# Constant rows of the attention stacks set once in SBUF, maxima in an array of their own, loops written out

### Which function is being tuned?

```python
x = x + 0.5 * ffn(layernorm(x))
x = x + attn(layernorm(x))
x = x + 0.5 * ffn(layernorm(x))

def ffn(x):            # 8 routed experts of 64 hidden units, top 2 by router; 2 shared experts
    gates = softmax(top2(x @ router_w + router_b))
    routed = sum_e gates[e] * ((silu(x @ w1[e]) * (x @ w3[e])) @ w2[e])
    return routed + sum_s (silu(x @ sw1[s]) * (x @ sw3[s])) @ sw2[s]

def attn(x):           # 16 heads of 8, causal, 1024 positions
    q, k, v = split(x @ w_qkv)
    q, k = rotate(q, cos, sin), rotate(k, cos, sin)
    return softmax(causal(q @ k.T / sqrt(8))) @ v @ w_o
```

### What does the change do?

The stacks' constant rows are no longer stored to DRAM for each batch. GpSimd fills `qst` with zeros and `kst` with ones once, at the end of the step of tile 0, and every load of a stack brings only the 24 changing rows of each of the four heads, in four transfers for each of the two stacks. The maxima have an array `m_d` in DRAM, zeroed by four small stores, and a ninth transfer loads their four rows. The loops that every run executes are written out in the program, and counts that came from registers are constants; the `If` blocks for the maxima keep their loops. The same edits of `count = ...` in functions that are left out below are of this one kind.

```diff
@@ -62,6 +62,8 @@
 BEFORE = ATT_TILES - RING
 TOP = 5
 
+STACK_IN = 16 * 9
+
 
 
 
...
@@ -125,6 +127,7 @@
         v_d = nc.dram_tensor("v_d", [ROUNDS, P, KB * 4 * 32], F32)
         o_d = nc.dram_tensor("o_d", [BATCH, P, SEQ], F32)
         l_d = nc.dram_tensor("l_d", [BATCH, P, SEQ], F32)
+        m_d = nc.dram_tensor("m_d", [BATCH, SETS, 4, SEQ], F32)
         g_d = nc.dram_tensor("g_d", [2, EXPERTS, TILE], F32)
 
 
...
@@ -188,7 +191,7 @@
         gb = ffn[:, 0:2 * ROUTED, :].rearrange("p (a c) t -> p a c t", a=2)
         hb = ffn[:, 2 * ROUTED:3 * ROUTED, :]
         hg = ffn[:, 3 * ROUTED:3 * ROUTED + CHUNKS, :]
-        mrow, ones = sb("mrow", [P, P]), sb("ones", [P, P])
+        mrow = sb("mrow", [P, P])
         mrT = sb("mrT", [32, P], F32R)
         ident_b, mask_b = sb("ident_b", [P, P], BF16), sb("mask_b", [P, P], BF16)
 
...
@@ -278,30 +281,23 @@
 
         def heads_in(eng, t, p, b):
 
-            count = eng.compute_val((b + 1) * (128 * SETS))
-            eng.wait_ge(consts_ready, 1)
+            count = (b + 1) * (128 * SETS)
             eng.wait_ge(o_out, count)
             if counted(t):
-                count = eng.compute_val(t)
-                eng.wait_ge(consts_ready, 1)
+                count = t
                 eng.wait_ge(o_norm, count)
             eng.dma_start(oc[:, :], o_d[b, :, p * TILE:(p + 1) * TILE]).then_inc(o_in, 16)
             eng.dma_start(lc[:, :], l_d[b, :, p * TILE:(p + 1) * TILE]).then_inc(o_in, 16)
 
         block = ctx.enter_context(nc.Block())
 
-        def tile_steps(eng, step):
+        def tile_steps(step):
 
 
             def peeled(t):
                 step(t, t // 2, t % 2, lambda k: 0 <= t + k < TILES)
 
-            for t in range(-2, 2):
-                peeled(t)
-            with eng.Fori(0, (TILES - 4) // 2) as i:
-                step(i * 2 + 2, i + 1, 0, lambda k: True)
-                step(i * 2 + 3, i + 1, 1, lambda k: True)
-            for t in range(TILES - 2, TILES + 2):
+            for t in range(-2, TILES + 2):
                 peeled(t)
 
 
...
@@ -328,14 +324,11 @@
             sp.dma_start(xs[:, KB:, :], x_t[:, KB:, :]).then_inc(xr_in, 16)
             sp.wait_ge(zero_rows_ready, 1)
             for b in range(BATCH):
-                for stack, row in ((qs_d, mrow), (ks_d, ones)):
-                    sp.dma_start(stacked(stack, b, 3).rearrange("h d (a q) -> h d a q", q=P),
-                                 row[:, :].unsqueeze(1).to_broadcast([P, KB, P])).then_inc(zero_rows_out, 16)
+                sp.dma_start(m_d[b].rearrange("s g (a q) -> (s g a) q", q=P), mrow[:, :]).then_inc(zero_rows_out, 16)
 
             def gates_out(S, t, p, reused):
 
-                count = sp.compute_val(t + 1)
-                sp.wait_ge(consts_ready, 1)
+                count = t + 1
                 sp.wait_ge(S.gT, count)
                 if reused:
                     sp.wait_ge(S.gated, ROUTED * (t - 1))
...
@@ -368,8 +361,13 @@
 
             def stack_in(b, s, p, done):
 
-                sp.dma_start(qst[:, p, :].bitcast(F32), qs_d[b, s]).then_inc(done, 16)
-                sp.dma_start(kst[:, p, :].bitcast(F32), ks_d[b, s]).then_inc(done, 16)
+                for stack, src in ((qst, qs_d), (kst, ks_d)):
+                    for g in range(4):
+                        sp.dma_start(stack[32 * g:32 * g + 24, p, :].bitcast(F32),
+                                     src[b, s, 32 * g:32 * g + 24, :]).then_inc(done, 16)
+
+            def maxima_in(b, s, p, done):
+                sp.dma_start(qst[24:P:32, p, :].bitcast(F32), m_d[b, s]).then_inc(done, 16)
 
             def values_in(b, s, p):
                 sp.dma_start(vv[:, p].rearrange("p k g c -> p (k g c)"), v_d[b * SETS + s]).then_inc(v_in[p], 16)
...
@@ -380,9 +378,11 @@
                 for kind in range(2):
                     sp.wait_ge(rot_out[kind], 48 * (TILES - 2))
                 sp.wait_ge(v_out, 16 * SETS * (TILES - 2))
-                sp.wait_ge(zero_rows_out, 32 * BATCH)
+                sp.wait_ge(zero_rows_out, 16 * BATCH)
+                sp.wait_ge(stacks_clear, 2)
                 for p in range(2):
                     stack_in(0, p, p, att_in[p])
+                    maxima_in(0, p, p, att_in[p])
                 for p in range(2):
                     values_in(0, p, p)
 
...
@@ -419,37 +419,35 @@
 
                 for p in range(2):
                     stack_in(0, p, p, m_in)
+                    maxima_in(0, p, p, m_in)
             for kind in range(2):
                 sp.wait_ge(rot_out[kind], 48 * TILES)
             sp.wait_ge(v_out, 16 * SETS * TILES)
 
 
             def round_in(b, s, n):
-                count = sp.compute_val((n + 1) * ATT_TILES)
-                sp.wait_ge(consts_ready, 1)
+                count = (n + 1) * ATT_TILES
                 sp.wait_ge(s_ready, count)
                 stack_in(b, s, s % 2, att_in[s % 2])
-                count = sp.compute_val(round_done(n))
-                sp.wait_ge(consts_ready, 1)
+                maxima_in(b, s, s % 2, att_in[s % 2])
+                count = round_done(n)
                 sp.wait_ge(probs_free, count)
                 values_in(b, s, s % 2)
 
             def sums_out(b, s, n):
-                count = sp.compute_val(2 * n + 4)
-                sp.wait_ge(consts_ready, 1)
+                count = 2 * n + 4
                 sp.wait_ge(o_copied, count)
                 for g in range(4):
                     sp.dma_start(o_d[b, 32 * s + 8 * g:32 * s + 8 * g + 8, :], oT[32 * g:32 * g + 8, :]).then_inc(o_out, 16)
 
             def inverses_out(b, s, n):
-                count = sp.compute_val(n + 1)
-                sp.wait_ge(consts_ready, 1)
+                count = n + 1
...
@@ -524,7 +522,6 @@
 
 
                 pool.memset(vst[:, :, :, :, DH:32], 1.0).then_inc(v_clear, 1)
-                pool.memset(ones[:, :], 1.0)
                 pool.memset(mrow[:, :], 0.0).then_inc(zero_rows_ready, 1)
                 pool.memset(ident_b[:, :], 0.0)
                 link(pool.memset(mask_b[:, :], 0.0))
...
@@ -574,8 +570,7 @@
 
             def gated(S, t, p, c):
 
-                count = pool.compute_val(t * CHUNKS + (c + 1))
-                pool.wait_ge(consts_ready, 1)
+                count = t * CHUNKS + (c + 1)
                 pool.wait_ge(S.h, count)
                 if c == 0:
                     pool.wait_ge(S.g_in[p], (t - p + 2) * 16)
...
@@ -653,10 +644,12 @@
                 if there(0) and not there(-1):
                     projection_weights_low()
 
+                    pool.memset(qst[:, :, :].bitcast(F32), 0.0).then_inc(stacks_clear, 1)
+                    pool.memset(kst[:, :, :].bitcast(F32), 1.0).then_inc(stacks_clear, 1)
+
             def heads(t):
 
-                count = pool.compute_val((t + 1) * 32)
-                pool.wait_ge(consts_ready, 1)
...
@@ -702,7 +694,7 @@
                     for u in range(2):
                         mask(base, c, u)
 
-            with pool.Fori(0, ROUNDS // 2 - 1) as i:
+            for i in range(ROUNDS // 2 - 1):
                 for u in range(2):
                     masks(i * (2 * ATT_TILES) + u * ATT_TILES, DIAGONAL)
             masks((ROUNDS - 2) * ATT_TILES, DIAGONAL)
...
@@ -861,7 +853,7 @@
                     act.mul(mrT[:, :], ps[0:32, 4, 0:P], -1.0).then_inc(m_neg, 1)
 
 
-            with act.Fori(0, ROUNDS // 2) as i:
+            for i in range(ROUNDS // 2):
                 for u in range(2):
                     for k in range(ATT_TILES):
                         w = i * (2 * ATT_TILES) + (u * ATT_TILES + k)
...
@@ -934,8 +924,7 @@
                 dve.wait_ge(S.logits, t + 1)
                 dve.tensor_tensor(lg[:, :, :], psF.rearrange("p (j e) -> p j e", j=SUB)[:, :, 0:EXPERTS],
                                   rb[:, :].unsqueeze(1).to_broadcast([P, SUB, EXPERTS]), ALU.add).then_inc(S.top, 1)
-                count = dve.compute_val(t * TOP + 1)
-                dve.wait_ge(consts_ready, 1)
+                count = t * TOP + 1
                 dve.wait_ge(S.top, count)
                 for j in range(SUB):
...
@@ -1470,15 +1457,15 @@
                         scores(base + k, k, p, k)
                     elif more:
                         if k == ATT_TILES:
-                            pe.wait_ge(att_in[1 - p], (i + p) * 32 + 32)
+                            pe.wait_ge(att_in[1 - p], (i + p) * STACK_IN + STACK_IN)
                         scores(base + k, k, 1 - p, k - ATT_TILES)
                     if k in SUMMED_AFTER:
                         values(base, n, p, SUMMED_AFTER[k])
 
-            pe.wait_ge(att_in[0], 32)
+            pe.wait_ge(att_in[0], STACK_IN)
             for k in range(AHEAD):
                 scores(k, k, 0, k)
-            with pe.Fori(0, ROUNDS // 2 - 1) as i:
+            for i in range(ROUNDS // 2 - 1):
                 for u in range(2):
                     round_of(i * (2 * ATT_TILES) + u * ATT_TILES, i * 2 + u, u, True, i)
```

(60 more changed lines are left out.)

### What does the profiler show before the change?

The page is one execution under the profiler, slowest core; times in us unless marked ns, Lnnn a source line. Parts: engine busy times, 40 slices in busy tenths (PEclk is TensorE's granted clock), DMA queues, the critical chain, the costliest instruction groups (busy, mean ns, idle before and its releaser), DMA issues.

```text
span 625.6 us, 13005 instructions
## 1 busy us (share of the span) xinstructions
PE 541.3 (87%) x3890; PEld 332.0 (53%) x3890; DVE 405.7 (65%) x813; ACT 404.7 (65%) x618; POOL 296.0 (47%) x452
## 2 busy tenths in 40 slices
PE   3446988988977599999999999999999778988995
PEld 2345767876866333333333333333333567777885
DVE  5819898899864505555555555555556779888873
ACT  3317445345533399999999999999998333333421
POOL 6126468568846233333333333333335345555543
PEclk9959989999988789999999999999999989999998
DMA  8932365575748913333333333333332334453442
GB/s 227 258 68 69 70 194 162 138 210 173 199 140 276 364 63 98 110 114 115 116 117 117 117 117 117 113 101 102 112 86 51 96 81 118 127 114 106 103 106 52
DMA packets 50674, 81.64 MB, mean 131 GB/s; under 512 B 7504, under 2 KB 22224, under 8 KB 50640
## 3 DMA queue, kind: packets, MB, share of 16 engines
q1 hardware_dynamic: 48912, 78.09, 44.0%
q10 hardware_dynamic: 1728, 3.15, 1.5%
HBM read 49.50 MB, written 31.72 MB: 130 GB/s over the span
## 4 chain that ended last, share of the span: by engine, by line
PE 46%; DMA 12%; DVE 3%; POOL 2%; issue 2%; ACT 1%; SPq 1%; ACTq 0%; POOLq 0%; DVEq 0%
PE ps L1451 22%; PE ps L1432 18%; DMA pr<-g_d 9%; PE ps L1306 3%; DMA g_d<-gT 2%; POOL pr L584 2%; DVE half L1182 1%; PE ps L1254 1%; PE ps L1255 1%; PE ps L1259 1%; SPq L345 1%; DMA rot<-l_d 1%; DVE half L1015 0%; ACT pr L870 0%; ACT gT L761 0%
## 5 line engine op out<-in xcount | busy, mean ns | idle before, releaser
L870 ACT ACTIVATE pr<-ps 128x1024 f32<-128x1024 f32 x288 | 264.3, 1539 | 3.4 <-PE ps L1432 3.4
L696 POOL TENSOR_SCALAR_AFFINE_SELECT pr<-pr 128x256 f32<-128x256 f32 (+1 forms) x224 | 98.1, 455 | 160.8 <-ACT pr L870 160.6
L1451 PE MATMUL ps<-pr,vv 128*32 128x512 f32 (+3 forms) x1536 | 154.5, 498 | 1.6 <-POOL pr L696 1.6
L1432 PE MATMUL ps<-qst,kst 32*128 32x512 f32 (+2 forms) x768 | 131.2, 429 | 3.1 <-issue 2.2
L1432 PEld LDWEIGHTS ps<-qst,kst 32*128 32x128 f32 x768 | 64.2, 186 | 120.9 <-ACT pr L870 99.9
L1306 PE MATMUL ps<-w,pr 128*128 128x128 f32 x640 | 89.2, 290 | 35.0 <-POOL pr L584 35.0
L768 ACT ACTIVATE tu<-ps 128x512 f32<-128x512 f32 x80 | 47.3, 591 | 102.9 <-PE ps L1259 101.8
L1306 PEld LDWEIGHTS ps<-w,pr 128*128 128x128 f32 x640 | 84.3, 203 | 44.4 <-POOL pr L584 28.0
L584 POOL TENSOR_TENSOR pr<-pr 128x512 f32<-128x512 f32 x64 | 81.8, 1293 | 46.7 <-DMA pr<-g_d 42.7
L1182 DVE RECIPROCAL half<-half 128x1024 f32<-128x1024 f32 x15 | 98.3, 6552 | 0.5
L971 DVE SCALAR_TENSOR_TENSOR tu<-tu,ps 128x512 f32<-128x512 f32 x80 | 54.4, 680 | 38.3 <-ACT tu L768 37.2
(11 more groups left out here) (132 smaller groups left out, 667.1 us busy)
## 6 DMA issues: line engine op xcount, KB each, us to landing
pr<-g_d SPq DMA_DIRECT2D x32, 512.0 KB, 6.7
v_d<-vst SPq DMA_DIRECT2D x32, 256.0 KB, 2.9
qst<-qs_d SPq DMA_DIRECT2D x16, 512.0 KB, 3.6
kst<-ks_d SPq DMA_DIRECT2D x16, 512.0 KB, 4.4
vv<-v_d SPq DMA_DIRECT2D x16, 512.0 KB, 3.3
qs_d<-rh SPq DMA_DIRECT2D x16, 256.0 KB, 3.3
ks_d<-rh SPq DMA_DIRECT2D x16, 256.0 KB, 3.8
qs_d<-mrow SPq DMA_DIRECT2D x4, 512.0 KB, 6.8
```

The costliest lines, as they stand in the source:

```text
L696: ins = pool.affine_select(out=blocks, in_=blocks, compare_op=ALU.is_ge, fill=0.0, base=0, pattern=[[0, blocks.shape[1]], [1, P]], channel ...
L870: act.activation(pr[:, k % PROBS, :], psS[k % RING], ACT.Exp, scale=SCALE).then_inc(exp_done, 1)
L1432: ins = pe.matmul(psS[k % RING][:, h * TILE + at:h * TILE + at + n], kst[rows, p, kb * P:(kb + 1) * P], qst[rows, p, q:q + n], start=True, ...
L1451: ins = pe.matmul(psO[32 * g:32 * g + 32, h, q - h * TILE:q - h * TILE + w], vv[:, p, kb, g, :], pr[:, (2 * c + g // 2) % PROBS, x:x + w], ...
```

### How long did it take before?

| | before |
|---|---|
| median of three runs | 626.01 us |
| profiled execution: its time, its span | 627.28 us, 625.6 us |
| busy: PE, DVE, ACT, POOL | 541.3, 405.7, 404.7, 296.0 us |
| attention's exponentials (ACT, 288 of them) | 264.3 us busy, 3.4 us idle before them |
| PE busy, window 20 to 60 us | 20.48 of 40 us, granted clock 0.83 |
| PE busy, window 30 to 45 us | 5.53 of 15 us, granted clock 0.54 |
| PE busy, window 100 to 150 us | 43.25 of 50 us, granted clock 0.97 |
| PE busy, window 232.5 to 249 us | 16.50 of 16.50 us, granted clock 1.00 |
| gates, from issue to landing, 5 to 70 us | store 1.4 us, load 6.5 us (medians) |
| first product of hidden units and gates (POOL) | starts at 38.16 us |

### What was expected?

Attention was taken as bound by ScalarE's exponentials and TensorE's products, with changes only in the first FFN step, attention's entry and FFN loops. 626.0 - 10 - 1 + 1 + 2.5 - 2 = 616.5; predicted 616 us, range 609 to 622.

### What happened to the run time?

The edit saved 1.6% of the run time.

The changed kernel takes 615.84 us, median of four runs (614.85 to 618.07), against 625.49 us in the four runs of the kernel before: the ratio is 0.984, 95% interval 0.9807 to 0.9873. In a second comparison, with more runs of before, it took 614.8 us against 626.85 us, ratio 0.9811, interval 0.9755 to 0.9866. The span in the profile after is 613.7 us, the one before 625.6 us.

The account below looks back on a forecast made before the run.

Parts of the forecast that it names:

- The first gates, 10 us: First FFN step: with SyncE free at about 12 us, GpSimd starts near 28 instead of 38.16; 10 us gained.
- The clock after the first wait, 1 us: First FFN step: TensorE's clock, fallen after its wait (0.54 granted from 30 to 45 us), mostly stays up; 1 us gained.
- The fills of the stacks, 1 us lost: Two 128x2048 fills on GpSimd cost 3.7 us, of which waits already there hide most; 1 us lost.
- The entry to attention, 2.5 us lost: Eighteen stack loads instead of four delay rotated rows and first exponentials; fewer bytes give some back; 2.5 us lost.
- Loops and counts, 2 us gained: FFN stages: written-out loops drop register arithmetic and branches between steps; 2 us gained by estimate.
- Attention itself, no change: Attention rounds: ScalarE and TensorE stay busy without a gap, about 16.5 us a round, loads arrive early; no change.
- the feared way to 630 us: Projection stage: GpSimd and 24-row loads delay rotated rows, longer code is fetched between full queues; about 630 us; slower 0.03.

### Why was the prediction right in its outcome and wrong in several of its terms?

The main cause of the gain is that SyncE no longer issues eight 512 KB stores of constant rows ahead of the first tile's gates. Those stores held SyncE from 9.43 to 25.9 us while the gates were ready at 18.65; in the changed kernel the gates' store is issued at 18.59 us and GpSimd's first product starts at 27.55 instead of 38.16 us. With the eight stores only moved behind the gates, and every byte still stored, the kernel took 617.3 us against 626.1. The second cause is that counts ahead of waits are constants and no longer computed in registers: with loops written out, constant counts and the constant rows as before it took 619.3 us against 626.1.

Point by point, against a sum of 626.0 - 10 - 1 + 1 + 2.5 - 2 = 616.5 us, and 615.84 us measured:

- **The first gates, 10 us.** Right: GpSimd's first product of hidden units and gates came 10.6 and 10.5 us earlier in the two traces of the changed kernel, and 10.1 us with the constant rows changed alone. Two steps inside were off. SyncE was expected to be free at about 12 us; the four 64 KB stores took it 6.63 us, 1.66 us each, until 15.8 us, and it was still in time for gates at 18.31. And gates out at 19 us with 1.4 us of store and 6.5 of load add up to 26.9 us, not to the 28 that the term was taken from; the product started at 27.55. The Trainium skill, "DMA: Bandwidth & Descriptors", section "Anatomy of one DMA — SWDGE (gpsimd) path", says that a wait for a semaphore happens on the issuing sequencer before dispatch, and that the DMA engines only consume their queues. The traces agree so far as they show it, on SyncE: the gates were ready at 18.65 us, and their store was issued at 26.03, behind the last of the eight stores ahead of it.
- **The clock after the first wait, 1 us.** The clock was expected to stay up for the most part. It fell here too, after a wait of only 2.77 us: the four products from 30.48 to 31.90 us took 0.77 and 0.63 us, where others take 0.48 and 0.40. From the first down product to the next gates it was 5.71 us before and 5.18 after: 0.5 us gained and not 1.
- **The fills of the stacks, 1 us lost.** They take 1.81 us each, 3.6 together where 3.7 were forecast, and the step that they stand in, from one tile's transposed gates to the next, is 0.3 us longer (34.04 to 55.37 us against 45.18 to 66.23). But the step of before had its granted clock at 0.92 and that of after at 1.00, so the 0.3 us are not what the fills alone cost, and no run took them out by themselves.
- **Not foreseen in the first stage: 2.7 us lost in the third step** (third to fourth transposed gates), from 20.12 us (66.23 to 86.35) to 22.79 (55.37 to 78.16); 22.77 in the second trace. VectorE is busy for 21.21 of them. TensorE waits 3.24 us for VectorE's product with the sines and cosines and then runs six products at 0.63 us. With only the eight stores moved, and no fills, the third step took 20.53 us but the second 24.5, and the way from the first to the fourth transposed gates was as long: 59.6 us, against 59.9 in the changed kernel and 67.7 before. So of some 10 us won at the first gates 8 were left at the fourth either way. That VectorE got ahead in the long first wait before, and falls behind without it, is a reading of these traces and was not tried.
- **The entry to attention, 2.5 us lost.** Right mechanism, too small: 4.3 us in one trace, 3.1 in the other, 5.6 with the constant rows changed alone. Eighteen stack loads ahead of the rotated rows' stores took 7.8 us of issue, 0.43 us each, not 0.35; three of the four in the trace before had already taken 0.43. That is 6.0 us of issue more, of which 3.1 to 5.6 reached the first exponential; what part fewer bytes played in the rest is not shown. ScalarE stood 9.32 us instead of 5.23. With the second round's loads behind those stores the lag was 0.83 us again and the kernel took 610.6 us.
- **Loops and counts, 2 us gained.** The term that was mis-sized most, and its mechanism half wrong. With loops written out and counts constant, and the constant rows as before, the kernel took 619.3 us against 626.1. Behind attention four traces with constant counts take 139.6 to 140.6 us, four with register counts 145.1 to 146.0: 5.5 us. The prediction named branches as well; with the loops written out and the register counts kept the kernel took 625.9 us against 626.9, ratio 0.9982 (0.9947 to 1.0018), and 145.7 us behind attention, so branches bring nothing there and nothing clear of the noise in all. Computing a count in a register and waiting a second time costs little at one place: the store of gates is issued 0.32 us after the transposed gates' copy started, or 0.28. Of the 5.5 us, 0.5 are there at the stage's first transposed gates, 1.6 behind its first down product and some 2 in one later step; the rest is spread. The 1.6 and the 2 are seen in TensorE's clock. With register counts TensorE waits 3.17 to 3.52 us ahead of the first down product of the second FFN, and behind that wait its products of 512 columns take 0.63 us at the lower level; with constant counts the clock is low some 12 us earlier, where TensorE has time to spare, and the same products behind the first down product take 0.39. From that product to the next gates it is 5.2 us against 3.6 in all eight traces. Each trace with register counts has one more such stretch later; in the two where it lies within a step the step takes 17.7 and 18.1 us against 15.2 to 15.7 with constants. The Trainium skill, "TensorE: Matmul & The Clock Gate", section "Loop structure matters more than you think", says that a loop with a long wait for a DMA ahead of every product leaves TensorE cold. The traces agree as to the 3.17 to 3.52 us, which here are waits for GpSimd; that the clock was also low after waits of 2.07 us in the changed kernel shows that the length of one wait does not decide it.
- **Attention itself, no change.** Right within 0.8 us: from the first to the last exponentials 263.06 us before, 263.61 and 263.82 after.
- **Not foreseen at the end of the first stage: 2.6 us gained** in the first trace. From the eighth transposed gates to the first scores it took 45.3 us before and 42.7 after (42.9 in the second trace). It is 42.9 and 43.0 us with the loops written out and the constant rows as before, with constant counts and with register counts, and 44.4 and 45.6 in the two other traces with loops. That points to the loops, but one trace each, and 44.4 us in the changed kernel with ten of its twenty loads at the entry moved behind the rotated rows' stores, also without loops, leave it open.

So the total was hit in part by luck, as errors cancelled. In the first trace of the changed kernel the counts gave 3.9 us more than forecast behind attention, the end of the first stage 2.6, the first gates 0.6, and the step of the fills lost 0.7 less; against that stand 2.7 us lost in the third step, 1.8 more at the entry, 0.5 less from the clock and 0.5 in attention. The sum is -10.8 us at the first scores, +4.3 at the entry, +0.5 in attention, -5.9 behind it: -11.9 us of span, where the forecast terms make -9.5 and the medians differ by 9.7 and 12.1. Of the feared way to 630 us, late rotated rows cost 3 to 4 us at the entry, and the longer straight code cost nothing that can be told: with the loops written out alone the ratio was 0.9982.

What stays open: the two parts alone gain 7.8 us (constant rows) and 6.7 us (loops and counts), together 14.5, and the change as a whole 9.7 and 12.1 us in its two comparisons. With loops and counts alone 3.7 us were gained up to the first exponential, and how much of this remains next to the earlier gates is not told apart. The first stage also wanders by itself: its middle, from the fourth to the eighth transposed gates, took 80.4 to 84.1 us in traces of kernels that have the same work there, so single traces don't settle it. Also open is why register counts move the place where the clock falls; the eight traces show only that they go together.

### What carries over to other kernels?

An engine that issues DMAs is a queue in itself: read how long its issues take, not only how many bytes they carry, and put what nobody needs yet behind what the next step waits for. Cutting a transfer into more pieces saves bytes and costs issue time at the place where the pieces stand; here eighteen loads cost 3 to 6 us at one place, and in the steady rounds nothing (263.06 us of attention before and with the constant rows changed alone). Where counts are known when the program is written, make them constants; writing out the loop without that brought nothing clear of the noise here. And look where the clock is low, not only for how long: the same low clock cost nothing here where TensorE had to wait in any case.

### What did the runs show of the hardware that was not expected?

- The issue of a small store can take nearly as long as that of a large one while the DMA engines are busy: four stores of 64 KB took 1.66 us each with a DMA share of 0.90 (9 to 16 us), and eight of 512 KB took 0.68 to 2.99 us each, 2.0 us in the mean. With the eight stores moved behind the first gates, from 21.96 us on, one of them took 4.66 us. The gates' store, with the others out of the way, took 0.34 us.
- Register counts with their extra waits weigh more than a loop's branches: 5.5 us of some 145 in the second FFN, and no change clear of the noise from the written-out loops alone.
- The same low clock costs 1.6 us or nothing, by where it lies: behind the first down product of the second FFN the next gates came 5.2 us later instead of 3.6, and ahead of it the first down product still started 10.5 to 10.9 us after the gates, as at full clock.
- TensorE's products ran at the lower clock (0.63 us) after waits of 2.07, 2.26 and 2.77 us, and in other places waits of 2.26 and 2.47 us were followed by products at the full clock (0.48 and 0.39 us): the wait before the product alone does not tell which.
